# First attention on eight cores: keys moved and scores made by four 64x64 quarters of the array, two head groups per turn of the loops

## The chip, the cores and the metric

The kernel runs on one Trainium2 chip, on all 8 of its cores at once, as one launch without exchange between cores. Each core takes half of one batch's final rows: core c works on batch c // 2 and half c % 2, and both cores of a batch compute the first layer's attention in full. The metric is the device time in microseconds of the slowest core. A core has a matrix engine (PE, whose weight loads are listed apart as PEld), VectorE (DVE), ScalarE (ACT), GpSimd (POOL) and a queue engine for transfers (SP).

## What is computed

Two transformer layers with a modulated norm, an attention and an FFN with weights rounded to a 4-bit grid. The change lies in the first layer's attention, a path attention with 32 heads of 8 channels over 512 tokens:

```python
Mw = jnp.where(strict, jnp.einsum('bhtd,bhsd->bhts', wh, wh) * bh[..., None], 0.0)
rhs = jnp.where(strict, jnp.einsum('bhtd,bhjd->bhtj', wh, kh) * bh[..., None], 0.0)
Bmat = jax.scipy.linalg.solve_triangular(Mw + jnp.eye(t, dtype=Mw.dtype), rhs, lower=True)
qk = jnp.einsum('bhid,bhjd->bhij', qh, kh)
qw = jnp.where(incl, jnp.einsum('bhid,bhtd->bhit', qh, wh), 0.0)
logits = (qk - jnp.einsum('bhit,bhtj->bhij', qw, Bmat)) * SCALE
logits = jnp.where(incl, logits, -1e+30)
p = jax.nn.softmax(logits, axis=-1)
o = jnp.einsum('bhij,bhjd->bhid', p, vh)
```

In words: each token reflects all earlier keys of its head a little further, and a query meets the keys as moved by all tokens up to its own.

## The kernel before

Tokens are taken in 64 chunks of 8. The 32 heads form two groups (r = 0, 1) of 16 heads, so that a group's 16 x 8 channels fill 128 partitions. `start` projects, `sweep` works out within each chunk what its 8 tokens do (`seen`, `lg`), and `path_attention`, which the change touches most, then goes through the chunks. `order` is chunk 0 of group 0, chunk 0 of group 1, chunk 1 of group 0 and so on, 128 steps n; each engine runs one loop over n, written out by hand, and engines meet through counting semaphores alone.

For one step n, chunk i of group r:

- PE, `scores(n)`: the matmul at L688 moves the keys of all earlier tokens (`z`, 128 channels x 8i columns) past this chunk with the block-diagonal weights `bdh`, into the bank `ps_z[n % 2]`; the matmul at L694 makes the scores of the chunk's 8 queries of 16 heads against the same columns with `bdq`, into `ps_s[n % 3]`. All data are fp32; the trace lists each fp32 matmul as two weight loads and two matmul records. Both weights are block diagonal: 16 blocks of 8 x 8 on the diagonal of 128 x 128.
- ACT: copies the moved keys back (`z`, L753), then the exponential with the sum of the row (L758).
- DVE, `largest(n)`: copies the chunk's own 8 columns `lg` into the bank (L784), then takes the maximum (L786).
- PE, `turn(n - 2)`: transposes the probabilities two steps back, one 128 x 128 tile per 128 columns (L703); DVE, `copy_turned(n - 2)`, copies them to `probT` (L643).
- Every four chunks of a group PE, `values`, multiplies `probT` with `v` in pieces of 32 columns (L719); it waits for the turned copies of these four chunks. Every eight chunks DVE, `extract`, reads the output bank (L792, L796).
- From step 64 to step 117 DVE also does one step of rounding FFN weights per n (`weight_step`).

POOL builds `bdh` and `bdq` four chunks at a time (`blocks_of`, L648) when the chunks that used the buffer are done; DVE builds the very first two. `scores(n)` waits for the copy of the keys of step n - 2 and, ahead of L694, for the exponential of step n - 3.

Of the kernel before, what the change touches and what calls it, by code (L numbers as in the profile page):

```python
# [21 lines left out]
P = 128  # L22
# [4 lines left out]
D = 128  # L27
# [5 lines left out]
H0, HD, REP = 32, 8, 2  # L33
HG = P // HD
NG = H0 // HG
C = 8
# [151 lines left out]
def start(nc, a, keep):  # L188

    with ExitStack() as ctx:  # L190
# [36 lines left out]
        CONV = (0, 2, 1, 3)  # L227
        HALF = 3 * D

        with nc.Block() as block:  # L230
            @block.sync
            def _(sp):
                sp.dma_start(keep["x"][:], a["x"]).then_inc(x_in, 16)
                sp.dma_start(cond[:], a["cT"]).then_inc(cond_in, 16)
                sp.dma_start(wmod[:, 0, 0:HALF], a["wmod"][:, 0, 0:HALF]).then_inc(wmod_in[0], 16)
# [4 lines left out]
                sp.dma_start(wmod[:, 0, HALF:], a["wmod"][:, 0, HALF:]).then_inc(wmod_in[1], 16)  # L240
                sp.dma_start(wmod[:, 1, :], a["wmod"][:, 1, :]).then_inc(wmod_in[2], 16)
                for n in LATER:
                    sp.dma_start(keep[n][:], a[n]).then_inc(keep["later_in"], 16)

            @block.gpsimd
            def _(pool):
# [22 lines left out]

                pool.wait_ge(keep["later_in"], 16 * len(LATER))  # L270
                for g in range(NG):
                    nc.gpsimd.tensor_copy(keep["seen"][g][:, C:2 * C, :], last(keep["diag8"][:], NCH)).then_inc(keep["cleared"], 1)
                    nc.gpsimd.memset(keep["pairs"][g][:, :, :, 1, :], 0.0).then_inc(keep["cleared"], 1)

            @block.tensor
            def _(pe):
                def modulation(k):
                    layer, half = k // 2, k % 2
                    if k:
                        pe.wait_ge(wmod_in[min(k, 2)], 16)  # L280
                        pe.wait_ge(mod_copied, k)
                    nc.tensor.matmul(pm[:, 0:HALF], cond_wide[:, layer, :], wmod[:, layer, half * HALF:(half + 1) * HALF],
                                     start=True, stop=True).then_inc(mod_done, 1)
# [53 lines left out]
            def _(act):  # L337
                def copy_mod(k):
                    act.wait_ge(mod_done, k + 1)
                    nc.scalar.copy(keep["mod"][:, k // 2, k % 2 * 3:k % 2 * 3 + 3, :].rearrange("p a b -> p (a b)"),  # L340
                                   pm[:, 0:HALF]).then_inc(mod_copied, 1)

# [92 lines left out]
def sweep(nc, keep):  # L435
# [7 lines left out]
    with ExitStack() as ctx:  # L443
# [23 lines left out]
        with nc.Block() as block:  # L467
# [67 lines left out]
            def _(pe):  # L535
# [15 lines left out]
                def logits(pair, g):  # L551

                    j = C - 2 - 2 * pair
                    pe.wait_ge(met[g], 2 * pair + 2)
                    for i in range(C - 1, j - 1, -1):
                        ins = nc.tensor.matmul(ps_l[g][:, j:j + 2, :].rearrange("p c n -> p (c n)"),
                                               keep["row_pick"][:, C - 1 - i:C - 1 - i + P],
                                               pairs[g][:, pair % 2, i, :, :].rearrange("p c n -> p (c n)"),
                                               start=(i == C - 1), stop=(i == j))
                    ins.then_inc(logits_done[g], 1)  # L560

                pe.wait_ge(keep["cleared"], NG * BCH + 2 * NG)
                for s in range(C):
# [10 lines left out]
def path_attention(nc, keep):  # L574
# [6 lines left out]
    with ExitStack() as ctx:  # L581
        m = Names(nc, ctx, "path")
        seen, lg, z = keep["seen"], keep["lg"], keep["z"]
        v = [keep["v"][:, :, r, :] for r in range(NG)]
        bdq, bdh = ([[m.sb(f"{n}{r}{k}", [P, BCH, P]) for k in range(2)] for r in range(NG)] for n in ("bdq", "bdh"))
        prob = keep["prob"]
# [59 lines left out]
        def blocks_of(eng, src, dst, k):  # L646

            return eng.tensor_tensor(  # L648
                dst[:].rearrange("p c (h d) -> p c h d", d=HD),
                src[:, :, k * BCH:(k + 1) * BCH].rearrange("p d c -> p c d").unsqueeze(2).broadcast_to([P, BCH, HG, C]),  # L650
                keep["same"][:].rearrange("p (h d) -> p h d", d=HD).unsqueeze(1).broadcast_to([P, BCH, HG, HD]), ALU.mult)

        with nc.Block() as block:
# [20 lines left out]
            def _(pe):  # L674
                def scores(n):
# [20 lines left out]

# [10 lines left out]
                def values(r, kb):  # L707
# [7 lines left out]
                    for j in range(tiles(last_chunk)):  # L715
                        rows = min(P, size(last_chunk) - j * P)
                        for hq in range(HG // QH):
                            q0 = hq * QH * HD
                            ins = nc.tensor.matmul(ps_o[q0:q0 + QH * HD, (r * OCH + at) * QH * C:(r * OCH + at + BCH) * QH * C]  # L719
                                                   .rearrange("p (c f) -> p c f", c=BCH),  # L720
                                                   v[r][0:rows, j, q0:q0 + QH * HD],
                                                   probT[r][kb % 2][0:rows, j, :, hq * QH * C:(hq + 1) * QH * C],
                                                   start=(j == 0), stop=(j == tiles(last_chunk) - 1))
                    ins.then_inc(pv_done, 1)

                def spread_sums(r):
                    pe.wait_ge(rd_ready, r + 1)
                    pe.wait_ge(z_copied, z_before(S))
                    nc.tensor.matmul(ps_z[r][:], keep["same"][:], rdiag[:].rearrange("p c i -> p (c i)"),
                                     start=True, stop=True).then_inc(r_done, 1)  # L730

                for n in range(END):
                    if n < S:
                        scores(n)
                    if LT <= n < S + LT:
                        turn(n - LT)
                    if n in values_at:
                        values(*values_at[n])
                    for r in range(NG):
                        if n == group_end[r] + 1:  # L740
                            spread_sums(r)

            @block.scalar
            def _(act):
                for n in range(S):
                    r, i = order[n]
                    col = r * NCH + i
                    if moves_z(i):
# [3 lines left out]

                        nc.scalar.copy(z[r][(i + 1) % 2][:, 0:C * i], ps_z[n % 2][:, 0:C * i]).then_inc(z_copied, 1)  # L753
                    act.wait_ge(max_done, n + 1)
                    if i >= BCH:
# [6 lines left out]
            def _(vec):  # L762
# [56 lines left out]
                blocks_of(nc.vector, seen[0][:, 0:C, :], bdq[0][0], 0).then_inc(first_ready, 1)  # L819
                for n in range(END):  # L820
                    if n < S:
                        largest(n)
                    if LT <= n < S + LT:
                        copy_turned(vec, n - LT)
                    if n >= S // 2:
                        weight_step(n - S // 2)
                    if n in extract_at:
                        extract(extract_at[n])
                    for r in range(NG):
                        if n == group_end[r]:  # L830
                            invert_sums(r)
                        if n == group_end[r] + 3:
                            divide(r)

# [444 lines left out]
def program(nc, a, out):  # L1279

    with ExitStack() as ctx:
        k = Names(nc, ctx, "keep")
        keep = {n: k.sb(n, SHAPES[n]) for n in ("x", "ident", "same") + LATER}
        keep["mod"], keep["att"], keep["x_own"] = k.sb("mod", [P, LAYERS, 6, D]), k.sb("att", [P, NG, T]), k.sb("x_own", [P, OT, D])
        keep["later_in"], keep["stored"] = k.sem("later_in"), k.sem("stored")
        keep["power"], keep["power_set"] = k.sb("power", [P, TT]), k.sem("power_set")
        keep["norm"] = {n: k.sem(n) for n in ("counted", "var_ready", "more_ready", "centred", "spread_ready", "inv_ready")}
# [83 lines left out]
```

## Time and profile before

| | |
|---|---|
| runs shown | 487.25, 487.4, 486.25 us (median 487.25) |
| the profiled execution | 486.96 us, its span 485.1 us |
| spans of the eight cores | 478.1 to 485.1 us |
| busy over the span: PE, PEld, DVE, ACT, POOL | 397.6, 249.7, 363.1, 185.7, 171.9 us |
| first attention's loops | about 114 to 324 us of the span |

### The profile page before, as it was taken

How to read it: one execution, taken by the hardware profiler on the slowest of the kernel's cores; microseconds unless marked ns; L12 is line 12 of the kernel's file. 1: busy time of each engine (PE TensorE's matmuls, PEld its weight loads, DVE VectorE, ACT ScalarE, POOL GpSimd, SP SyncE). 2: the span in 40 equal slices, each digit the busy share in tenths (PEclk: the TensorE clock that was granted, in tenths of full speed). 3: DMA queues.
4: the chain of work that ended last, by engine and by line, in shares of the span. 5: the costliest groups of instructions: out<-in, count | busy, mean ns of one | idle time of the engine just before them, and what ended most of it. 6: DMA issues, size and time to landing. Idle time of an engine off the chain costs nothing. (4 is left out here: it accounts for less than half of the span.)

```text
span 485.1 us, 6793 instructions; the slowest of 8 cores (478.1 to 485.1 us)
## 1 busy us (share of the span) xinstructions
PE 397.6 (82%) x2274; PEld 249.7 (51%) x2274; DVE 363.1 (75%) x793; ACT 185.7 (38%) x538; POOL 171.9 (35%) x149
## 2 busy tenths in 40 slices
PE   1757777755999899889999999986676998999785
PEld 0222444424888778566566555544354544555533
DVE  4779899998467887979989788684895455665474
ACT  1183000031446666444554554531211246656120
POOL 6950466725767675505552365001001000000000
PEclk9995699987559999989999999996679899999959
DMA  6900000000000000000000000000000000000000
GB/s 177 292 29 1 0 1 1 0 0 1 1 1 1 1 1 1 3 0 1 1 1 2 1 0 1 2 1 0 0 0 3 0 0 1 0 1 1 1 2 11
DMA packets 3750, 6.62 MB, mean 14 GB/s; under 512 B 1611, under 2 KB 2635, under 8 KB 3499
## 3 DMA queue, kind: packets, MB, share of 16 engines
q1 hardware_dynamic: 3603, 5.92, 4.0%
q0 software_dynamic: 112, 0.26, 0.3%
q8 instruction: 19, 0.31, 0.3%
q14 instruction: 16, 0.13, 0.1%
HBM read 6.05 MB, written 0.13 MB: 13 GB/s over the span
## 5 line engine op out<-in xcount | busy, mean ns | idle before, releaser
L758 ACT ACTIVATE keep_prob<-path_s,path_nmax 128x8 f32<-128x8 f32 (+42 forms) x128 | 61.4, 479 | 86.3 <-DVE path_nmax L786 84.6
L688 PE MATMUL path_z<-keep_z,path_bdh 128*128 128x8 f32 (+61 forms) x248 | 84.1, 424 | 6.0 <-DVE path_bdq L648 6.0
L694 PE MATMUL path_s<-keep_z,path_bdq 128*128 128x8 f32 (+62 forms) x252 | 84.4, 420 | 0.0
L648 POOL TENSOR_TENSOR path_bdh<-keep_seen,keep_same 128x512 f32<-128x512 f32 x31 | 49.0, 1580 | 86.2 <-PE path_s L694 76.4
L703 PE MATMUL path_t<-keep_ident,keep_prob 128*128 128x128 f32 x320 | 61.0, 289 | 6.1 <-ACT keep_prob L758 5.9
L643 DVE COPY keep_probT<-path_t 128x128 f32<-128x128 f32 (+3 forms) x128 | 61.5, 481 | 0.4 <-PE path_t L703 0.4
L703 PEld LDWEIGHTS path_t<-keep_ident,keep_prob 128*128 128x128 f32 x320 | 45.8, 156 | 30.5 <-issue 12.7
L694 PEld LDWEIGHTS path_s<-keep_z,path_bdq 128*128 128x128 f32 x252 | 50.5, 219 | 15.9 <-issue 8.6
L786 DVE TENSOR_REDUCE path_nmax<-path_s 128x1 f32<-128x8 f32 (+42 forms) x128 | 54.9, 429 | 4.4
L648 POOL TENSOR_TENSOR path_bdq<-keep_seen,keep_same 128x512 f32<-128x512 f32 x31 | 50.6, 1634 | 0.0
L688 PEld LDWEIGHTS path_z<-keep_z,path_bdh 128*128 128x128 f32 x248 | 43.4, 219 | 13.3 <-issue 6.3
L753 ACT COPY keep_z<-path_z 128x8 f32<-128x8 f32 (+61 forms) x124 | 45.0, 363 | 12.3 <-PE path_z L688 12.2
L784 DVE COPY path_s<-keep_lg 128x8 f32<-128x8 f32 x128 | 21.1, 164 | 36.8 <-PE path_s L694 35.5
L541 PE MATMUL sweep_v<-keep_probT,keep_same 128*128 128x512 f32 (+7 forms) x64 | 30.5, 606 | 19.2 <-DVE keep_probT L474 19.2
L524 POOL TENSOR_TENSOR sweep_kprod<-keep_moved,keep_w 128x64 f32<-128x64 f32 (+6 forms) x14 | 18.9, 1347 | 36.8 <-SPq L467 19.8
L719 PE MATMUL path_o<-keep_probT,keep_v 128*32 128x128 f32 (+3 forms) x640 | 26.8, 287 | 4.0 <-DVE keep_probT L643 3.9
L1204 POOL COPY att_wide<-att_rinv 128x256 f32<-128x256 f32 x8 | 3.2, 400 | 74.0 <-DVE att_rinv L1239 74.0
L1185 ACT ACTIVATE att_prob<-att_s,att_nmax 128x512 f32<-128x512 f32 x32 | 21.8, 686 | 19.7 <-DVE att_nmax L1235 19.7
L1235 DVE TENSOR_REDUCE att_nmax<-att_s 128x2 f32<-128x1024 f32 x16 | 19.5, 1222 | 8.8 <-PE att_s L1100 8.8
L541 PEld LDWEIGHTS sweep_v<-keep_probT,keep_same 128*128 128x128 f32 x64 | 11.7, 220 | 27.9 <-DVE keep_probT L474 20.2
L758 ACT ACTIVATION_READ_ACCUMULATOR keep_prob<-path_s,path_nmax 128x1 f32 x128 | 25.0, 195 | 0.0
L511 ACT COPY keep_z<-keep_moved 128x512 f32<-128x512 f32 x4 | 4.1, 1136 | 52.7 <-DVE keep_moved L496 52.7
(213 smaller groups left out, 649.2 us busy)
## 6 DMA issues: line engine op xcount, KB each, us to landing
keep_wqkvT<-in_wqkvT SPq DMA_DIRECT2D x1, 1536.0 KB
keep_wg<-in_wg SPq DMA_DIRECT2D x1, 704.0 KB
start_qkvb<-in_qkvb SPq DMA_DIRECT2D x1, 512.0 KB, 6.8
keep_b_v<-in_b_v SPq DMA_DIRECT2D x1, 512.0 KB
keep_woT<-in_woT SPq DMA_DIRECT2D x1, 512.0 KB
start_wmod<-in_wmod SPq DMA_DIRECT2D x2, 192.0 KB, 6.9
start_wmod<-in_wmod SPq DMA_DIRECT2D x1, 384.0 KB, 6.3
keep_wd<-in_wd SPq DMA_DIRECT2D x1, 352.0 KB
```

The source lines that it names most:

```text
L541: ins = nc.tensor.matmul(ps_v[g][:, lo:c0 + BANK, :].rearrange("p c n -> p (c n)"), keep["same"][:], prod[g][:, lo:c0 + BANK, :].rearrange ...
L643: nc.vector.tensor_copy(probT[r][kb % 2][:, 0:j, i % BCH, :], ps_t[n % 2][:, 0:j * P].rearrange("p (j f) -> p j f", f=P))\
L648: return eng.tensor_tensor(dst[:].rearrange("p c (h d) -> p c h d", d=HD), src[:, :, k * BCH:(k + 1) * BCH].rearrange("p d c -> p c d").un ...
L688: nc.tensor.matmul(ps_z[n % 2][:, 0:C * i], bdh[r][i // BCH % 2][:, i % BCH, :], now, start=True, stop=True).then_inc(z_done, 1)
L694: nc.tensor.matmul(ps_s[n % 3][:, 0:C * i], bdq[r][i // BCH % 2][:, i % BCH, :], now, start=True, stop=True).then_inc(s_done, 1)
L703: ins = nc.tensor.transpose(ps_t[n % 2][:, j * P:(j + 1) * P], prob[r][i % BCH][:, j * P:(j + 1) * P], keep["ident"][:])
L719: ins = nc.tensor.matmul(ps_o[q0:q0 + QH * HD, (r * OCH + at) * QH * C:(r * OCH + at + BCH) * QH * C] .rearrange("p (c f) -> p c f", c=BCH ...
L753: nc.scalar.copy(z[r][(i + 1) % 2][:, 0:C * i], ps_z[n % 2][:, 0:C * i]).then_inc(z_copied, 1)
L758: nc.scalar.activation(prob[r][i % BCH][:, 0:size(i)], ps_s[n % 3][:, 0:size(i)], ACT.Exp, bias=nmax[:, col:col + 1], accum_out=rsum[:, co ...
L784: nc.vector.tensor_copy(ps_s[n % 3][:, C * i:size(i)], lg[r][:, C * i:size(i)]).then_inc(own_in, 1)
L786: nc.vector.tensor_reduce(nmax[:, col:col + 1], ps_s[n % 3][:, 0:size(i)], AX_X, ALU.max, negate=True).then_inc(max_done, 1)
L1185: nc.scalar.activation(prob[n % 2][k][:], ps_s[n % 2][:, k, :], ACT.Exp, bias=nmax[:, n, k:k + 1], accum_out=rsum[:, n, k:k + 1]).then_inc ...
```

## The change

The two weights of a chunk keep only the two 64 x 64 blocks on their diagonal: `bdh` and `bdq` are 64 columns wide in place of 128, the upper 64 partitions holding the weights of the upper 8 heads. Each L688 becomes two matmuls, rows 0 to 63 into partitions 0 to 63 and rows 64 to 127 into partitions 64 to 127; each L694 becomes two that cross over, rows 0 to 63 into partitions 64 to 127 and the other way round. So the four matmuls of a chunk use four different 64 x 64 quarters of the array. The scores of the upper heads now lie in the lower half of the partitions; the constants that depend on it (`pick` for `row_pick`, `crossed` for `same` at the division) are made by POOL in `start`, with `same8`, in seven steps one after the other, and `values` takes the other half of the columns of `probT`. The loops of PE and DVE go by pairs n, n + 1 (the same chunk of both groups): first both scores, then both turns, then values; on DVE first both `largest`, then both `copy_turned`, then the rest. ACT copies the keys of both steps ahead of both exponentials.

```diff
-        bdq, bdh = ([[m.sb(f"{n}{r}{k}", [P, BCH, P]) for k in range(2)] for r in range(NG)] for n in ("bdq", "bdh"))
+        bdq, bdh = ([[m.sb(f"{n}{r}{k}", [P, BCH, HALF]) for k in range(2)] for r in range(NG)] for n in ("bdq", "bdh"))
...
+                    lower, upper = slice(0, HALF), slice(HALF, P)
                     if moves_z(i):
-                        nc.tensor.matmul(ps_z[n % 2][:, 0:C * i], bdh[r][i // BCH % 2][:, i % BCH, :], now,
-                                         start=True, stop=True).then_inc(z_done, 1)
+                        for rows in (lower, upper):
+                            ins = nc.tensor.matmul(ps_z[n % 2][rows, 0:C * i], bdh[r][i // BCH % 2][rows, i % BCH, :], now[rows, :],
+                                                   start=True, stop=True)
+                        ins.then_inc(z_done, 1)
                     if n >= 3:
 
                         pe.wait_ge(exp_done, n - 2)
                     if i:
-                        nc.tensor.matmul(ps_s[n % 3][:, 0:C * i], bdq[r][i // BCH % 2][:, i % BCH, :], now,
-                                         start=True, stop=True).then_inc(s_done, 1)
+                        for rows, heads in ((upper, lower), (lower, upper)):
+                            ins = nc.tensor.matmul(ps_s[n % 3][rows, 0:C * i], bdq[r][i // BCH % 2][heads, i % BCH, :], now[heads, :],
+                                                   start=True, stop=True)
+                        ins.then_inc(s_done, 1)
...
-                for n in range(END):
-                    if n < S:
-                        scores(n)
-                    if LT <= n < S + LT:
-                        turn(n - LT)
-                    if n in values_at:
-                        values(*values_at[n])
...
+                for pair in range(0, END, NG):
+                    both = range(pair, min(pair + NG, END))
+                    for n in both:
+                        if n < S:
+                            scores(n)
+                    for n in both:
+                        if LT <= n < S + LT:
+                            turn(n - LT)
+                    for n in both:
+                        if n in values_at:
+                            values(*values_at[n])
```

PE's rows around chunk 48 of both groups before (`z`, `s`, `t`, `o` in a name are the banks of moved keys, scores, turned tiles and output; the number is the bank):

```order
L688 MATMUL path_z0<-keep_z00,path_bdh00 128x384
L694 MATMUL path_s0<-keep_z00,path_bdq00 128x384
L703 MATMUL path_t0<-keep_ident,keep_prob03 128x128 x3
L688 MATMUL path_z1<-keep_z10,path_bdh10 128x384
L694 MATMUL path_s1<-keep_z10,path_bdq10 128x384
L703 MATMUL path_t1<-keep_ident,keep_prob13 128x128 x3
L719 MATMUL path_o<-keep_probT01,keep_v 32x128 x12
L688 MATMUL path_z0<-keep_z01,path_bdh00 128x392
```

and now:

```order
L703 MATMUL path_z0<-keep_z00,path_bdh00 64x384 x2
L711 MATMUL path_s0<-keep_z00,path_bdq00 64x384 x2
L703 MATMUL path_z1<-keep_z10,path_bdh10 64x384 x2
L711 MATMUL path_s1<-keep_z10,path_bdq10 64x384 x2
L721 MATMUL path_t0<-keep_ident,keep_prob03 128x128 x3
L721 MATMUL path_t1<-keep_ident,keep_prob13 128x128 x3
L738 MATMUL path_o<-keep_probT01,keep_v 32x128 x12
L703 MATMUL path_z0<-keep_z01,path_bdh00 64x392 x2
```

The four matmuls of a pair are eight of half the rows and half the columns of weights, both groups' scores stand ahead of both groups' turns, and the values of group 0 still follow the second turn.

VectorE's rows at the same chunk before (`lg` to the bank, maximum, turned copy, a step of rounding):

```order
L784 COPY path_s0<-keep_lg0 128x8
L786 TENSOR_REDUCE path_nmax<-path_s0 128x1
L643 COPY keep_probT01<-path_t0 128x3x128
L101 TENSOR_SCALAR path_grid<-path_grid 88x512
L784 COPY path_s1<-keep_lg1 128x8
L786 TENSOR_REDUCE path_nmax<-path_s1 128x1
L643 COPY keep_probT11<-path_t1 128x3x128
L103 TENSOR_TENSOR path_xn<-path_xn,path_grid 88x512
```

and now:

```order
L813 COPY path_s0<-keep_lg0 128x8
L815 TENSOR_REDUCE path_nmax<-path_s0 128x1
L813 COPY path_s1<-keep_lg1 128x8
L815 TENSOR_REDUCE path_nmax<-path_s1 128x1
L656 COPY keep_probT01<-path_t0 128x3x128
L656 COPY keep_probT11<-path_t1 128x3x128
L103 TENSOR_SCALAR path_grid<-path_grid 88x512
L105 TENSOR_TENSOR path_xn<-path_xn,path_grid 88x512
```

The copy that PE's values of group 0 wait for (`probT01`) now follows both maxima, and two steps of rounding stand one behind the other.

## Rows read from the trace of the kernel before

**Rows 1.** The profile page, its first line.
```profile
span 485.1 us, 6793 instructions; the slowest of 8 cores (478.1 to 485.1 us)
```

**Rows 2.** Four stretches: length, busy PE, PEld, DVE, ACT, POOL (instructions), clock, DMA.
```profile
118.80:147.00 28.20, 27.66 (x160) 24.65 (x160) 15.88 (x78) 12.57 (x74) 21.70 (x15) 0.50 0.00 1
147.00:190.30 43.30, 40.34 (x355) 33.86 (x348) 33.72 (x122) 28.24 (x117) 28.18 (x20) 1.00 0.01 2
190.30:302.10 111.80, 106.00 (x753) 68.00 (x752) 98.13 (x224) 55.87 (x163) 52.40 (x37) 0.98 0.00 1
302.10:323.60 21.50, 20.57 (x165) 12.17 (x167) 15.27 (x33) 11.30 (x28) 0.00 (x0) 1.00 0.00 1
```

**Rows 3.** Waits between 118.8 and 323.6 us: in total, times, longest.
```profile
DVE path_s L784 <- PE path_s L694: 35.5, 48, 1.8
```

**Rows 4.** Timeline of PE, one chunk of 472 columns: start, length, what.
```profile
301.10 0.96 PE L688 MATMUL path_z<-keep_z,path_bdh 128*128 128x472 f32 x2
301.90 0.95 PE L694 MATMUL path_s<-keep_z,path_bdq 128*128 128x472 f32 x2
302.69 0.60 PE L703 MATMUL path_t<-keep_ident,keep_prob 128*128 128x128 f32 x4
303.13 0.57 PE L688 MATMUL path_z<-keep_z,path_bdh 128*128 128x480 f32 x1
```

**Rows 5.** Timeline of PE at three places with pieces or full arrays.
```profile
253.46 0.86 PE L719 MATMUL path_o<-keep_probT,keep_v 128*32 128x128 f32 x24
254.25 0.93 PE L688 MATMUL path_z<-keep_z,path_bdh 128*128 128x392 f32 x2
...
324.94 1.13 PE L729 MATMUL path_z<-path_rdiag,keep_same 128*128 128x512 f32 x2
...
420.55 1.13 PE L1100 MATMUL att_s<-att_kT,att_qT 64*128 64x512 f32 x4
421.61 1.08 PE L1122 MATMUL att_o<-att_probT,att_v 128*64 128x256 f32 x8
```

**Rows 6.** Timeline of PE's weight loads around values of one group.
```profile
154.23 0.16 PEld L719 LDWEIGHTS path_o<-keep_probT,keep_v 128*32 128x32 f32 x8 [0.17 <-issue]
154.59 0.30 PEld L688 LDWEIGHTS path_z<-keep_z,path_bdh 128*128 128x128 f32 x2 [0.20 <-issue]
```

**Rows 7.** Timeline of DVE, one chunk of 184 columns.
```profile
166.19 0.17 DVE L784 COPY path_s<-keep_lg 128x8 f32<-128x8 f32 x1
166.39 0.35 DVE L786 TENSOR_REDUCE path_nmax<-path_s 128x1 f32<-128x184 f32 x1
166.66 0.42 DVE L643 COPY keep_probT<-path_t 128x256 f32<-128x256 f32 x1
167.00 0.17 DVE L784 COPY path_s<-keep_lg 128x8 f32<-128x8 f32 x1
```

**Rows 8.** Timeline of PE, one chunk of 24 columns at 1.2 GHz.
```profile
122.94 0.46 PE L688 MATMUL path_z<-keep_z,path_bdh 128*128 128x24 f32 x2
123.22 0.60 PE L694 MATMUL path_s<-keep_z,path_bdq 128*128 128x24 f32 x2
123.65 0.45 PE L703 MATMUL path_t<-keep_ident,keep_prob 128*128 128x128 f32 x1
123.90 0.46 PE L688 MATMUL path_z<-keep_z,path_bdh 128*128 128x24 f32 x2
```

**Rows 9.** Timeline of DVE, the first two blocks of weights.
```profile
114.40 2.33 DVE L648 TENSOR_TENSOR path_bdh<-keep_seen,keep_same 128x512 f32<-128x512 f32 x1 [0.32 <-PEq L467]
116.65 2.23 DVE L648 TENSOR_TENSOR path_bdq<-keep_seen,keep_same 128x512 f32<-128x512 f32 x1
```

**Rows 10.** Busy time by engine, columns as in rows 2, in two later stretches.
```profile
205.00:208.40 3.40, 1.64 (x29) 0.91 (x28) 3.33 (x9) 1.60 (x7) 0.59 (x1) 1.00 0.00 0
208.40:211.80 3.40, 3.40 (x23) 2.31 (x23) 2.04 (x5) 1.36 (x4) 0.00 (x0) 0.50 0.00 0
```

**Rows 11.** The profile page, group of POOL's products in the sweep.
```profile
L524 POOL TENSOR_TENSOR sweep_kprod<-keep_moved,keep_w 128x64 f32<-128x64 f32 (+6 forms) x14 | 18.9, 1347 | 36.8 <-SPq L467 19.8
```

More of the change, by code:

```diff
@@ L34 @@
 HG = P // HD
+HALF = P // 2
+HH8 = HG // 2
 NG = H0 // HG
@@ L227, in start @@
         CONV = (0, 2, 1, 3)
-        HALF = 3 * D
+        MODS = 3 * D
         with nc.Block() as block:
@@ L270, in _ @@
                 pool.wait_ge(keep["later_in"], 16 * len(LATER))
+                pool.wait_ge(same_in, 16)
+                place = Steps(pool, keep["placed"])
+                place(nc.gpsimd.memset(keep["pick"][:], 0.0))
+                for lo, hi in ((0, HALF), (HALF, P)):
+                    other = HALF - lo
+                    place(nc.gpsimd.tensor_copy(keep["pick"][lo:hi, other:other + HALF + C], keep["row_pick"][lo:hi, lo:hi + C]))
+                    place(nc.gpsimd.tensor_copy(keep["same8"][lo:hi, :], keep["same"][lo:hi, lo:hi]))
+                for lo, hi in ((0, HALF), (HALF, P)):
+                    other = HALF - lo
+                    place(nc.gpsimd.tensor_copy(keep["crossed"][:, lo:hi], keep["same"][:, other:other + HALF]))
                 for g in range(NG):
@@ L281, in modulation @@
                         pe.wait_ge(mod_copied, k)
-                    nc.tensor.matmul(pm[:, 0:HALF], cond_wide[:, layer, :], wmod[:, layer, half * HALF:(half + 1) * HALF],
+                    nc.tensor.matmul(pm[:, 0:MODS], cond_wide[:, layer, :], wmod[:, layer, half * MODS:(half + 1) * MODS],
                                      start=True, stop=True).then_inc(mod_done, 1)
@@ L728, in spread_sums, with keep_moved @@
                     pe.wait_ge(z_copied, z_before(S))
[L729 removed]
+                    nc.tensor.matmul(ps_z[r][:], keep["crossed"][:], rdiag[:].rearrange("p c i -> p (c i)"),
                                      start=True, stop=True).then_inc(r_done, 1)
[L732 to L741 removed]
+                for pair in range(0, END, NG):
[9 more added lines that the diff above has]
+                            values(*values_at[n])
+                        for r in range(NG):
+                            if n == group_end[r] + 1:
+                                spread_sums(r)
             @block.scalar
             def _(act):
[L745 removed]
+                def keep_moved(n):
                     r, i = order[n]
[L747 removed]
                     if moves_z(i):
@@ L753, in _ @@
                         nc.scalar.copy(z[r][(i + 1) % 2][:, 0:C * i], ps_z[n % 2][:, 0:C * i]).then_inc(z_copied, 1)
+                for n in range(S):
+                    r, i = order[n]
+                    col = r * NCH + i
+                    if n % NG == 0:
+                        for k in range(n, n + NG):
+                            keep_moved(k)
                     act.wait_ge(max_done, n + 1)
@@ L819, in _ @@
                 blocks_of(nc.vector, seen[0][:, 0:C, :], bdq[0][0], 0).then_inc(first_ready, 1)
[L820 to L833, printed above, removed]
+                for pair in range(0, END, NG):
+                    both = range(pair, min(pair + NG, END))
+                    for n in both:
+                        if n < S:
+                            largest(n)
+                    for n in both:
+                        if LT <= n < S + LT:
+                            copy_turned(vec, n - LT)
+                    for n in both:
+                        if n >= S // 2:
+                            weight_step(n - S // 2)
+                        if n in extract_at:
+                            extract(extract_at[n])
+                        for r in range(NG):
+                            if n == group_end[r]:
+                                invert_sums(r)
+                            if n == group_end[r] + 3:
+                                divide(r)
 def project_out0(nc, keep):
```

18 lines of the change are left out of this document (11 added, 7 removed).

## The prediction, made before the changed kernel was run

> **What bounds the kernel now.** I read the views from the whole to one chunk: the span, the busy times by stretch, the waits, then single rows.
>
> The profiled execution took 486.96 us for a span of 485.1 [rows 1], so 1.86 us lie around the span, and it stands 0.3 us below the median of 487.25; the sum is made against 486.96. A measurement of this kernel can tell about 0.3% (1.5 us) from no change.
>
> The change works in the first attention, from 114.4 to 323.6 us. Cut in four stretches [rows 2]: A (118.8 to 147.0, granted clock 0.50, that is 1.2 GHz), B (147.0 to 190.3), C (190.3 to 302.1, where VectorE also rounds FFN weights) and D (302.1 to 323.6). PE is busy for 93 to 98% of each. But VectorE is no small second: its busy time is 15.88, 33.72, 98.13 and 15.27 us, so it is idle for 12.3, 9.6, 13.7 and 6.2, together 41.8. Of this 35.5 us are waits of the copy of `lg` for the scores of PE [rows 3]. That is the ceiling: a PE of no cost at all could give back about 42 us here, not the half of PE's time that the diff suggests, because VectorE reads every score and copies every turned tile.
>
> How close the two are is seen in a chunk without values. On PE at 472 columns z starts at 301.10, s at 301.90, the turns at 302.69, the next z at 303.13 [rows 4]: 0.80 each, or 1.69 ns per column, and 0.11 per turned tile. On VectorE, where nothing ends before it, a chunk of 184 columns takes 166.19 to 167.00, 0.81 us: 0.20 for the copy, 0.27 for the maximum, 0.34 for the turned copy [rows 7]. PE's own bill for that chunk is 2 x 0.31 + 2 x 0.11 = 0.84. So in B they run side by side, and PE leads only where chunks grow or values come between.
>
> **The change, part by part.**
>
> *Quarters.* Moves and scores of a chunk become four fp32 matmuls of 64 rows and 64 columns, in four different quarters of the array. Do such pieces run together? Three rows say yes for the parts. In the later attention four matmul records of 64 rows and 512 columns, two row halves, take 1.13 us, as long as the two records of one full matmul of 512 columns (L729), and the next begins 1.06 after the first; the values' 24 records of 32 columns, 12 matmuls of 128 moving columns, begin at 253.46 and are followed at 254.25, in 0.79 us, where one after another would take 12 x 0.216 = 2.6 [rows 5]. Row halves together and column quarters together are shown; both at once are not. I take all four together: z and s of a chunk cost 1.69 ns per column in place of 3.38. The other bound is that only two run together: then a chunk costs what it does now.
>
> *Change of shape.* From turns to values and back to z the weight loader stands 0.17 and 0.20 us without a releaser [rows 6]. Today that happens at the values alone, twice in eight chunks. After the change every pair of chunks goes from quarters to turns and back: 0.4 us per pair. The pair order is what keeps this from being 0.8.
>
> *Pairs.* VectorE takes largest, largest, copy, copy. PE's values of group 0 wait for the turned copy of a chunk whose copy now stands behind both maxima of the same pair; before, a whole chunk of PE work lay between. What waits behind these values on PE is the next z, and behind that VectorE. For B (196 columns, two tiles): VectorE 0.48 + 0.48 + 0.33 = 1.29 until the copy is done, values 0.53 (two thirds of the 0.79 above), change of shape 0.2, quarters 0.33, and 0.15 behind the stream until s is there (0.95 recorded for a stream of 0.79 in rows 4): 2.5, where VectorE is through with its pair at 1.63. So 0.9 us of idle per four pairs, and some 0.5 at the values of group 1, which only lengthen PE's pair. In C two rounding steps (about 1.2) fill most of this gap; I take 0.5. There too the two rounding steps of a pair stand back to back, the second waiting for the first: a dependent start on VectorE lies 0.04 behind the end (copy to maximum), an independent one 0.08 before it [rows 7], so 0.12 x 27 = 3 us.
>
> *Smaller block weights.* VectorE builds the first two blocks alone, in 2.33 and 2.23 us, and PE waits for them [rows 9]. Half as wide, they should take half: -2.2. Bounds 0 (the time is fixed cost) and 4.6 (all of it).
>
> *Seven more POOL steps in the first stage:* POOL waits 19.8 us after its last work there, and a step of its sweep takes 1.35 us on average [rows 11]; seven of these are 9.4, so they hide. Cost 0; without that cover up to 9.4.
>
> **The sum.**
> - First blocks: -2.2.
> - A: today 0.96 us per chunk at 1.2 GHz, of which z and s 0.71 and the turn 0.25 [rows 8], with only 24 columns: it is set by loading weights, not by columns. Half as many columns per load, several quarters at once: 0.2 to 0.35 for z and s; a pair 2 x 0.28 + 2 x 0.25 + 0.4 = 1.45 in place of 1.92, over 13.5 pairs -6.3, plus the value waits (3 x 0.4), less faster later chunks: I take -6. Bounds 0 and -12.3 (all idle of VectorE).
> - B: 18.5 pairs. PE 0.66 + 0.43 + 0.4 = 1.49, VectorE 1.63. The idle that stays: 1.4 in each of 4.6 groups of four pairs, 6.5 of 9.6. -3. Bounds +4 and -9.6.
> - C: PE at 368 columns 1.24 + 0.76 + 0.4 and 0.5 of values, 2.9 per pair; VectorE 98.13 / 27 = 3.63. VectorE sets the pace. In place of 13.7 idle stand 3.5 (seven value waits of 0.5), 3 of dependent steps and 2.5 of clock (below): -5 (4.7). Bounds +3 and -13.7.
> - D: five pairs at 488 columns; PE 1.65 + 0.88 + 0.4 = 2.9, today 4.1 (a chunk is 2.03 in rows 4), so 6 less; one value wait (B's 0.9 grown with the columns to some 2) and the values and the tail as now: -2.5. Bounds 0 and -6.2.
>
> Together -18.7: 486.96 - 18.7 = 468.3, said as **468 us**.
>
> **The clock.** PE will wait more. The rows show what that can do: from 205.0 to 208.4 PE was busy 1.64 of 3.40 us behind VectorE, and from 208.4 to 211.8 the granted clock was 0.50, VectorE busy only 2.04 [rows 10]. In C the new PE is needed 2.9 of 3.63 us, and less around the four places where VectorE reads the output; I allow one such fall at each: a pair that needs 5.6 us of PE at 1.2 GHz (worked out in rival 3) in place of 3.63 loses 3.4 x (1 - 3.63 / 5.6) = 1.2 in 3.4 us, of which PE's slack afterwards may take back half: 4 x 0.6, about 2.5.
>
> **The rivals.**
> 1. *The quarters take turns* (0.10). z's two quarters come from different row halves and write one bank, as do s's two. The row halves of rows 5 write two banks, the column quarters of rows 5 share their rows; no row shows two row halves in one bank. If the halves exclude each other there, z runs beside s at best, a chunk keeps 3.38 ns per column, and the change of shape comes on top: B 2.45 per pair against 2.34 now (+2), C 4.1 against 4.14 (0), A -3, first blocks -2.2, D +1: 485. The Trainium skill speaks for this rival: "TensorEngine Tiling (Array Packing)", Restrictions and Gotchas, says that different row tiles cannot use the same PSUM bank at the same time and that software has to see to it. By that rule the time would be the 485 of this rival; no row of this trace shows it.
> 2. *The pairs give it back* (0.14). Every pair, not only those with values, holds PE until VectorE has copied, or the copies of z ahead of both exponentials hold ScalarE. For it: in B PE and VectorE are level (1.49 and 1.63). Against it: in C and D ScalarE is busy half the time [rows 2]. If each pair of B and D loses 0.3 more and each of C 0.15, that is 7 + 4 more: 479.
> 3. *The clock stays low* (0.12; the other side). The columns streamed per chunk halve, so PE may stay at 1.2 GHz behind 147 us, or fall to it again and again in C. At that level a pair takes 3.3 in B (2.34 now) and 5.6 in C (4.14 now). Over all of B, C and D that is 18 + 39 + 8 = +65 in place of -10.5, so it is slower once more than a quarter of these stretches runs at 1.2 GHz; a third of them gives about 493. Against it: when PE is slow it is again what all wait for, and PE rows were full in such stretches before the clock rose [rows 2, 10].
>
> **The numbers.** Forecast (455 to 476) 0.62, rival 1 0.10, rival 2 0.14, rival 3 0.12, anything else 0.02. Up to 484 lie the forecast, rival 2, part of rival 1 and the faster end of rival 3; below 454 most of the idle of VectorE would have to go. So 454 to 484. Faster by over 0.3%: 0.62 + 0.14 + 0.05 and the rest, 0.81; within 0.3%: 0.06; slower: 0.13.
>
> **What would show it.** Right: the path stage is 18 to 20 us shorter; L703 (moves) and L711 (scores) of one chunk in the changed kernel begin within a few hundredths of a us of each other; VectorE is busy over 92% of C and its wait for the scores falls from 35.5 to some 15 us; at pairs with values of group 0 PE waits for the turned copy. Wrong: the two quarters of z one after the other (rival 1), waits of VectorE spread over all pairs (rival 2), a granted clock of 0.5 after chunk 30 beyond single short falls (rival 3), or first blocks that still take over 2 us.

## The result, and the profile of the changed kernel

The changed kernel takes 468.4 us, the median of four runs; without the one in which a die ran at a lower clock (486.5 us) it is 467.6, and all times and ratios below leave such runs out, while the expectations name some medians with them (468.4, 481.2, 511.6). Against the kernel before the ratio is 0.9604, with a 95% interval of 0.9573 to 0.9636. The profiled execution took 469.21 us:

```profile
span 467.2 us, 7801 instructions; the slowest of 8 cores (459.4 to 467.2 us)
```

The 17.9 us that are gone from the span of [rows 1] lie in the attention. I cut it where VectorE takes the maximum of step 0, 27, 64 and 118 and where the last division ends, in both kernels. Busy time by engine in the changed kernel, columns as in [rows 2]:

```profile
116.50:139.00 22.50, 20.41 (x274) 12.47 (x274) 15.82 (x80) 14.42 (x79) 12.78 (x16) 0.50 0.01 2
139.00:179.40 40.40, 35.32 (x493) 21.36 (x492) 31.68 (x117) 27.77 (x114) 15.20 (x19) 0.91 0.01 2
179.40:288.60 109.20, 90.48 (x977) 47.48 (x980) 97.43 (x225) 57.04 (x164) 31.57 (x36) 0.92 0.01 2
288.60:313.40 24.80, 19.50 (x228) 10.21 (x220) 20.37 (x39) 10.43 (x26) 0.00 (x0) 1.00 0.01 2
```

The kernel before, cut at the same steps (against [rows 2] the first stretch ends 2.2 us later, the third is 0.1 longer, and the last takes in the tail up to 330.9):

```profile
119.00:149.20 30.20, 29.80 (x181) 26.27 (x182) 16.84 (x82) 13.85 (x80) 23.43 (x16) 0.54 0.00 1
149.20:190.30 41.10, 38.14 (x328) 32.17 (x328) 32.60 (x116) 26.96 (x111) 26.24 (x18) 1.00 0.01 2
190.30:302.20 111.90, 106.10 (x753) 68.00 (x752) 98.23 (x224) 55.97 (x163) 52.40 (x37) 0.98 0.00 1
302.20:330.90 28.70, 25.00 (x206) 13.91 (x204) 20.66 (x40) 11.21 (x28) 0.00 (x0) 0.95 0.01 1
```

I call the four stretches A to D, as the prediction does. A gave 7.7 us, B 0.7, C 2.7, D 3.9. PE's busy time fell by 33 us, VectorE's by 3, and in C VectorE is busy 89% of the time, PE 83%: there the pace has passed to VectorE.

Do the four quarters run together? PE's timeline, start, length, what; "x2" and "x4" are records of one line that follow each other:

```profile
281.65 0.61 PE L703 MATMUL path_z<-keep_z,path_bdh 64*64 64x464 f32 x2
281.66 0.61 PE L711 MATMUL path_s<-keep_z,path_bdq 64*64 64x464 f32 x2
282.09 0.56 PE L703 MATMUL path_z<-keep_z,path_bdh 64*64 64x464 f32 x2
282.10 0.56 PE L711 MATMUL path_s<-keep_z,path_bdq 64*64 64x464 f32 x2
282.48 0.56 PE L703 MATMUL path_z<-keep_z,path_bdh 64*64 64x464 f32 x2
282.49 0.56 PE L711 MATMUL path_s<-keep_z,path_bdq 64*64 64x464 f32 x2
282.87 0.56 PE L703 MATMUL path_z<-keep_z,path_bdh 64*64 64x464 f32 x2
282.88 0.56 PE L711 MATMUL path_s<-keep_z,path_bdq 64*64 64x464 f32 x2
283.37 1.09 PE L721 MATMUL path_t<-keep_ident,keep_prob 128*128 128x128 f32 x8
284.39 0.61 PE L703 MATMUL path_z<-keep_z,path_bdh 64*64 64x472 f32 x2
```

Two quarters of moves and two of scores begin within 0.03 us, the four that complete the same fp32 matmuls 0.44 behind them, and the next two fours follow every 0.39: about 0.79 us for moves and scores of a chunk, where [rows 4] had 1.6. The pair takes 2.74 from 281.65 to 284.39: two chunks of 0.79, eight turned tiles of 0.11, and what is left, 0.29, for the change of shape there and back.

The first blocks on VectorE, with [rows 9] half as wide:

```profile
114.07 1.22 DVE L661 TENSOR_TENSOR path_bdh<-keep_seen,keep_same 128x256 f32<-128x256 f32 x1 [0.33 <-PEq L479]
115.23 1.12 DVE L661 TENSOR_TENSOR path_bdq<-keep_seen,keep_same 128x256 f32<-128x256 f32 x1
```

And the waits of the whole stretch, in total, times, longest:

```profile
DVE path_s L813 <- PE path_s L711: 23.3, 27, 1.8
...
PE path_o L738 <- DVE keep_probT L656: 19.9, 16, 2.5
```

VectorE's wait for scores fell from the 35.5 of [rows 3] only to 23.3, and PE has a new one: 16 times the values of group 0 wait for a turned copy. One of them, on PE and then on VectorE:

```profile
257.12 1.09 PE L721 MATMUL path_t<-keep_ident,keep_prob 128*128 128x128 f32 x8
260.64 1.10 PE L738 MATMUL path_o<-keep_probT,keep_v 128*32 128x128 f32 x28 [2.42 <-DVE keep_probT L656]
```
```profile
258.29 0.16 DVE L813 COPY path_s<-keep_lg 128x8 f32<-128x8 f32 x1
258.48 0.60 DVE L815 TENSOR_REDUCE path_nmax<-path_s 128x1 f32<-128x424 f32 x1
258.99 0.16 DVE L813 COPY path_s<-keep_lg 128x8 f32<-128x8 f32 x1
259.19 0.60 DVE L815 TENSOR_REDUCE path_nmax<-path_s 128x1 f32<-128x424 f32 x1
259.70 1.28 DVE L656 COPY keep_probT<-path_t 128x512 f32<-128x512 f32 x2
...
262.82 0.17 DVE L813 COPY path_s<-keep_lg 128x8 f32<-128x8 f32 x1 [1.05 <-PE path_s L711]
```

The turned tiles were ready at 258.2 (257.12 + 1.09), their copies stand behind two maxima, the values begin at 260.64, and the next pair's scores come so late that VectorE in turn waits 1.05. In a stretch with an earlier such wait the clock follows (busy time by engine, as above):

```profile
191.00:194.40 3.40, 1.51 (x10) 0.83 (x10) 3.29 (x10) 1.75 (x6) 0.21 (x1) 1.00 0.00 0
194.40:197.80 3.40, 2.04 (x28) 1.16 (x32) 2.81 (x7) 1.17 (x4) 0.00 (x0) 0.50 0.00 0
197.80:201.20 3.40, 3.40 (x26) 1.83 (x22) 1.93 (x6) 1.82 (x6) 0.00 (x0) 0.50 0.00 0
```

PE was busy 1.51 of 3.40 us, then the granted clock was 0.50 for 6.8 us. There are three such falls in C on this core, 17 us together.

### The profile page after: what moved, and what is told of

The parts are those of the page before. It is cut to its first block and busy times, and to the rows that moved or that the text cites. A ratio compares the mean times of both kernels' runs of the same rounds, so it can differ in the third digit from the quotient of the medians.

```text
span 467.2 us, 7801 instructions; the slowest of 8 cores (459.4 to 467.2 us)
## 1 busy us (share of the span) xinstructions
PE 364.3 (78%) x2774; PEld 200.9 (43%) x2774; DVE 357.5 (77%) x793; ACT 187.3 (40%) x538; POOL 128.8 (28%) x156
## 5 line engine op out<-in xcount | busy, mean ns | idle before, releaser
L711 PE MATMUL path_s<-keep_z,path_bdq 64*64 64x8 f32 (+62 forms) x504 | 80.9, 435 | 7.7 <-ACT keep_prob L787 7.5
L703 PE MATMUL path_z<-keep_z,path_bdh 64*64 64x8 f32 (+61 forms) x496 | 74.9, 429 | 3.8 <-DVE path_bdq L661 3.8
L661 POOL TENSOR_TENSOR path_bdh<-keep_seen,keep_same 128x256 f32<-128x256 f32 x31 | 27.4, 883 | 115.5 <-PE path_s L711 105.7
L656 DVE COPY keep_probT<-path_t 128x128 f32<-128x128 f32 (+3 forms) x128 | 56.5, 482 | 0.6 <-PE path_t L721 0.2
L721 PE MATMUL path_t<-keep_ident,keep_prob 128*128 128x128 f32 x320 | 54.5, 304 | 0.7 <-DVE keep_probT L656 0.7
L721 PEld LDWEIGHTS path_t<-keep_ident,keep_prob 128*128 128x128 f32 x320 | 36.3, 150 | 27.8 <-issue 14.5
L738 PE MATMUL path_o<-keep_probT,keep_v 128*32 128x128 f32 (+3 forms) x640 | 29.4, 308 | 19.9 <-DVE keep_probT L656 19.9
L703 PEld LDWEIGHTS path_z<-keep_z,path_bdh 64*64 64x64 f32 x496 | 31.9, 158 | 30.0 <-issue 20.7
L813 DVE COPY path_s<-keep_lg 128x8 f32<-128x8 f32 x128 | 20.8, 162 | 24.1 <-PE path_s L711 23.3
L711 PEld LDWEIGHTS path_s<-keep_z,path_bdq 64*64 64x64 f32 x504 | 30.8, 157 | 16.8 <-ACT keep_prob L787 15.8
L738 PEld LDWEIGHTS path_o<-keep_probT,keep_v 128*32 128x32 f32 (+3 forms) x640 | 16.9, 118 | 30.0 <-DVE keep_probT L656 23.9
L661 POOL TENSOR_TENSOR path_bdq<-keep_seen,keep_same 128x256 f32<-128x256 f32 x31 | 27.7, 895 | 0.0
```

Source lines behind the costliest of these rows:

```text
L656: nc.vector.tensor_copy(probT[r][kb % 2][:, 0:j, i % BCH, :], ps_t[n % 2][:, 0:j * P].rearrange("p (j f) -> p j f", f=P))\
L661: return eng.tensor_tensor(dst[:].rearrange("p c (h d) -> p c h d", d=HD), src[:, :, k * BCH:(k + 1) * BCH].rearrange("p d c -> p c d").un ...
L703: ins = nc.tensor.matmul(ps_z[n % 2][rows, 0:C * i], bdh[r][i // BCH % 2][rows, i % BCH, :], now[rows, :], start=True, stop=True)
L711: ins = nc.tensor.matmul(ps_s[n % 3][rows, 0:C * i], bdq[r][i // BCH % 2][heads, i % BCH, :], now[heads, :], start=True, stop=True)
L721: ins = nc.tensor.transpose(ps_t[n % 2][:, j * P:(j + 1) * P], prob[r][i % BCH][:, j * P:(j + 1) * P], keep["ident"][:])
L813: nc.vector.tensor_copy(ps_s[n % 3][:, C * i:size(i)], lg[r][:, C * i:size(i)]).then_inc(own_in, 1)
```

## Experiments

The theory was: four quarters together are the gain; what B and C fell short by is the wait of the values behind the pair order, and the clock falls behind those waits. The rivals: a good part of the gain is the pair order; the waits and falls cost nothing, because VectorE sets the pace.

**The pairs alone.** The kernel before, with the three loops by pairs of the change and nothing else.

> The kernel before with the loops by pairs alone; moves and scores stay full-array matmuls with blocks of 128 columns. My account (the gain is the four quarters running together, the pair order only costs): TensorE still sets the pace and now waits for the turned copy at the values of group 0 as well, 16 times by 0.3 to 0.8 us, so 5 to 12 us slower than before: 492 to 499 us. Rival (a good part of the gain comes from the pair order, which lets two chunks of either group overlap): faster than before, 478 to 485 us. The first two blocks stay at 2.3 and 2.2 us by both.

Measured: 511.3 us, ratio 1.0501 (1.0485 to 1.0517). The rival falls; my account (5 to 12 us) was right in kind and less than half of the size. Two groups of instructions from the profile (busy, mean ns, idle before):

```profile
L794 DVE COPY path_s<-keep_lg 128x8 f32<-128x8 f32 x128 | 21.1, 165 | 51.2 <-PE path_s L694 50.6
...
L719 PE MATMUL path_o<-keep_probT,keep_v 128*32 128x128 f32 (+3 forms) x640 | 28.7, 302 | 22.9 <-DVE keep_probT L643 22.9
```

The values wait 22.9 us for turned copies. Steps 64 to 95 take 76.8 us, where the kernel before took 62.0, at a mean clock of 0.87, so lower clock behind those waits is likely part of the loss.

**The quarters alone.** The changed kernel with the loops of before (`for n in range(END): scores(n); turn(n - LT); values; ...`).

> The changed kernel with the loops of before: quarters, but chunk after chunk instead of pairs of chunks. By the prediction's price of 0.4 us for a change of shape from quarters to turns and back, 62 more of them cost 25 us of TensorE, of which VectorE hides what lies in the weight-rounding stretch: A and B 8 to 13 us longer, less 4 for the value waits that go away, 473 to 478 us. By the rows of the changed kernel (turn to next quarter 0.20 in place of 0.11, quarter to turn about 0.1 more) a change of shape costs 0.2 for both ways, 12 us of TensorE, mostly in the shade of VectorE, and the waits of the values for the turned copies (19.9 us) shrink to the 4 of before: 463 to 469 us.

Measured: 479.3 us, ratio 0.9828 (0.979 to 0.9866), just above the first expectation, but neither named the main reason. Busy time of the slowest core in steps 0 to 26, 27 to 63, and 64 to 117:

```profile
115.60:141.70 26.10, 24.97 (x282) 13.71 (x282) 17.29 (x81) 14.14 (x80) 12.86 (x16) 0.51 0.01 2
141.70:193.10 51.40, 51.13 (x477) 21.98 (x476) 34.56 (x115) 28.37 (x111) 15.13 (x19) 0.62 0.01 2
193.10:297.50 104.40, 89.33 (x979) 40.58 (x977) 95.14 (x225) 56.54 (x165) 31.00 (x36) 0.95 0.01 2
```

C is 4.8 us shorter than in the changed kernel: the values wait 6.8 us in place of 19.9, and 10 us of it in place of 17 lie at the lower clock. A is 3.6 longer, which fits the second change of shape in each pair (0.27 us each, at 1.2 GHz). In B the clock stays at 1.2 GHz until 181 us, and B takes 51.4 where the changed kernel took 40.4.

**Values one pair later.** The changed kernel with

```
-        values_at = {pos[r, k * BCH + BCH - 1] + LT + 1: (r, k) for r, k in v_blocks}
+        values_at = {pos[r, k * BCH + BCH - 1] + LT + 2: (r, k) for r, k in v_blocks}
```

and the reading of the output two steps later (but for the last). The values of both groups now stand in the same pair.

> The changed kernel with the values of group 0 (and the reading of the output) one pair of chunks later, so that the turned copy is long done. Theory one (what B and C fell short by is the wait of the values for the turned copies behind both maxima, and the clock falls that follow these waits): TensorE's wait for turned copies falls from 19.9 us to under 4, VectorE's wait for scores from 24 to 10 to 14, the clock falls between 190 and 235 us go or become fewer, and the time is 458 to 463 us. Theory two (these waits lie off the path, since VectorE sets the pace, and the clock falls come from TensorE having too little work there whatever the order): within 1.5 us of 468.4, with the same falls.

Measured: 455.7 us, ratio 0.9352 (0.932 to 0.9385), which on the 486.8 of the kernel before in that session is the 455.3 of the later expectations; theory one, a little better than expected. The clock falls became fewer, as it said: 3 to 10 us of C at the lower clock, depending on the core, in place of 14 to 20.

```profile
DVE path_s L813 <- PE path_s L711: 11.1, 15, 1.5
...
PE path_o L738 <- DVE keep_probT L656: 0.3, 1, 0.3
```

**The waits filled with work.** Ahead of the values of group 0, in chunks 32 to 47 of the changed kernel:

```
+                    if r == 0 and 8 <= kb < 12:
+                        for _ in range(8):
+                            nc.tensor.matmul(ps_o[...], keep["ident"][:], keep["ident"][:], start=True, stop=True)
```

> The changed kernel with eight more matmuls of 128 columns (1.7 us at full clock) ahead of the values of group 0 in chunks 32 to 47, where TensorE waits 1.8 to 2.5 us for the turned copy; they write columns of the output that the values then write anew, so the result is as before. Theory one (the three falls of the granted clock between 194 and 232 us come from these idle stretches and cost about 0.7 us per 3.4 us of lower clock): granted clock 1.00 there, the stretch of weight rounding 3 to 4 us shorter, 464 to 466 us. Theory two (the falls cost nothing because VectorE sets the pace there and takes it back): clock 1.00, time within 1.5 us of 468.4. Theory three (TensorE's own work of the pair, not its idle time, decides): the falls stay and the time is 468 to 470.

Measured: 464.0 us, ratio 0.9533 (0.9517 to 0.9549). Theory one. Steps 64 to 95 on the slowest core (length, busy time by engine, clock):

```profile
177.00:233.80 56.80, 50.40 (x585) 30.12 (x586) 53.71 (x133) 31.51 (x98) 15.76 (x18) 1.00 0.01 2
```

The changed kernel's core took 62.6 for them, at a mean clock of 0.86. The values still wait there, 1.7 us of the wait now being matmuls, so the 5.8 us are the price of the falls: 1.2 per 3.4 us at 1.2 GHz. The other cores bear this out: all eight take 56.7 to 56.8 in the filled kernel; in the changed one six cores with 17 us at the lower clock take 62.6 to 63.1, two with 10 us take 59.9 and 60.2. On five cores a fall came back behind step 96, where nothing is filled in (47.6 to 48.5 us in place of 46.6), which is why the whole gained only 3.6.

**Rounding steps apart.** The kernel with values later, and in VectorE's pair:

```
                         if LT <= n < S + LT:
                             copy_turned(vec, n - LT)
+                        if n >= S // 2:
+                            weight_step(n - S // 2)
                     for n in both:
-                        if n >= S // 2:
-                            weight_step(n - S // 2)
```

> The kernel with values one pair later (455.3 us over its undisturbed runs), and in each pair a rounding step of the FFN weights behind each of the two turned copies, in place of both steps behind both copies, so that no step stands right behind the one it depends on. Theory one (the prediction's term: a dependent start on VectorE costs 0.12 us more than an independent one, 27 times, and VectorE is all but full in this stretch): the weight-rounding stretch is 2 to 3 us shorter, 452 to 453.5 us. Theory two (the later second copy holds TensorE's next turn or the order makes no difference): 455 us or more.

Measured: 450.9 us, ratio 0.9276 (0.9246 to 0.9307). Theory one: steps 64 to 95 and 96 to 117 take 53.6 and 42.6, together 96.2 us, where most cores of the kernel with values later take 99.0 (55.1 and 43.9).

```profile
174.40:228.00 53.60, 47.23 (x534) 24.93 (x532) 52.02 (x133) 31.50 (x98) 15.39 (x18) 0.97 0.01 2
228.00:270.60 42.60, 40.35 (x452) 20.71 (x452) 41.70 (x93) 25.48 (x66) 15.54 (x18) 1.00 0.01 2
```

VectorE is now busy 97% of it. A fall of the clock no longer costs anything here: two cores had one of 3.4 us in steps 64 to 95, six had none, and all took 53.5 to 53.6. This version beats both kernels: 36 us faster than before and, by the ratios, 16 faster than the change. The effect is plain in the stretch alone: averaged over the cores the span fell by only 1.4 us (448.7 to 447.3), and the rest of the 4.8 between the times is that the slowest core stands less far from the others.

**Scores alone in quarters.** The changed kernel with one full-array matmul and 128-column blocks for the moves.

> The changed kernel with quarters for the scores alone; the keys are moved by one full-array matmul with blocks of 128 columns again, and the pairs stay. Theory one (a full array has nothing idle that two quarters could use, so only four quarters together halve the cost, 0.79 us for moves and scores of 472 columns): two quarters of scores take as long as one full matmul did, changes of shape come on top, so no gain over the pairs alone: 511 to 522 us. Theory two (each matmul of half the rows and half the columns is cheaper by itself): half of the way from the pairs alone (511.6) to the changed kernel (468.4), about 490 us.

Measured: 533.5 us, ratio 1.0959 (1.0906 to 1.1012). Theory one, and dearer than the 511 to 522 that it said: the clock stays at 1.2 GHz for 55 to 61 us from 115 on, and A and B take 36 and 60 us where the pairs alone took 31 and 42. PE's timeline:

```profile
324.85 0.92 PE L704 MATMUL path_z<-keep_z,path_bdh 128*128 128x448 f32 x2
325.70 0.97 PE L711 MATMUL path_s<-keep_z,path_bdq 64*64 64x448 f32 x4
326.60 1.02 PE L704 MATMUL path_z<-keep_z,path_bdh 128*128 128x448 f32 x2
```

The full matmul holds PE 0.85, the two quarters 0.90, each with the change of shape that follows it: two quarters alone are no cheaper than the whole array.

**Full array, pairs, values later.** The pairs alone, with the values and the reading of the output placed as in the third experiment.

> The kernel before with the loops by pairs and the values one pair later, all matmuls on the full array: the fourth corner beside the pairs alone (511.6), the quarters alone (481.2) and both with values later (455.3). Theory one (the 25 us that the pairs alone cost come from the values that wait for turned copies, 22.9 us of TensorE, while TensorE sets the pace): back to 484 to 491 us, TensorE's wait for turned copies under 3 us. Theory two (the pair order costs by itself on the full array): over 500 us. By theory one the quarters are worth 30 to 35 us at this order, and the order alone nothing.

Measured: 483.1 us, ratio 0.9939 (0.9916 to 0.9961). Theory one: PE's wait for turned copies is gone, and the order with late values is even worth 3 us by itself. VectorE still waits for PE:

```profile
DVE path_s L794 <- PE path_s L694: 27.4, 41, 2.6
...
PE path_o L719 <- DVE keep_probT L643: 0.3, 1, 0.3
```

At this order the quarters are worth 28.6 us by the two ratios (0.9939 and 0.9352 of 487), a little less than the 30 to 35 expected.

**Work ahead of the first chunk.** The kernel with values later and `stay_awake(nc, keep, ps_o, 2)`, two full-array matmuls of 512 columns, ahead of PE's loop.

> The kernel with values one pair later, and two more full-array matmuls of 512 columns ahead of the first chunk, where TensorE waits 3.8 us for the first blocks. Theory one (the granted clock stays at 1.2 GHz in the first chunks because TensorE did little before them, and the higher clock, once granted, lasts): the first 27 steps take 17 to 18 us in place of 20.4, 450 to 453 us. Theory two (the work of these chunks themselves leaves the clock at 1.2 GHz, whatever came before): within 1.5 us of 455.3, the same 24 to 27 us of lower clock.

Measured: 453.7 us, ratio 0.9342 (0.9303 to 0.9381), no different from 0.9352. Theory two in the time. In the trace the low clock began 2 to 14 us after the first chunk, and then lasted 10 to 24 us. On the slowest core steps 0 to 26 took 19.9 us in place of 20.4; on the one core where it began after 14 us they took 17.2, theory one's figure, but the slowest core counts. The cores also show what lower clock costs in B (steps 27 to 63): 36.0 us on the core that had none there, 37.6 to 39.7 on those with 4 to 11 us of it, about a third of a us for each.

**Quarters in the old order, filled.** The second experiment with four more matmuls of 128 columns ahead of the values of chunks 8 to 31 (the wait for the reading of the output now stands ahead of them).

> The quarters alone, in the chunk order of before (481.2 us, granted clock 0.50 for 55 to 68 us from about 114 us on), with four more full-array matmuls of 128 columns ahead of the values of both groups in chunks 8 to 31, into columns of the output that the values then write anew: 12 times four, 1.7 us each at 1.2 GHz and 0.87 at 2.4. Theory one (what the quarters alone lose against the changed kernel between 140 and 193 us is the lower clock, which lasts because four quarters at once stream few columns, and the added columns end it): the clock rises before 160 us, steps 27 to 63 take under 45 us in place of 48 to 52, 472 to 477 us. Theory two (the clock stays where it was whatever is added, or the loss is TensorE's own work in that order): the added work comes on top, 486 to 492 us.

Measured: 480.0 us, ratio 0.9885 (0.9779 to 0.999), which does not separate it from the 0.9828 without the filling; neither expected time came. The clock did rise earlier, at 141 to 143 us in place of 169 to 182, and the one core whose clock then stayed at 1.00 took 44.9 us for steps 27 to 63, in spite of 32 added matmuls of 0.22 (6.9 us):

```profile
143.60:188.50 44.90, 42.21 (x544) 24.43 (x544) 32.28 (x116) 26.70 (x111) 15.30 (x19) 1.00 0.01 2
```

The others fell back once and took 46.4 to 47.8; without the filling the cores took 48 to 52, and in the changed kernel 39.5 to 41. So of the 8 to 11 us that the old order loses in B the lower clock is at least 3. If all of the added work lay on the path it could be the whole; the runs do not separate this from the second change of shape.

## Why the prediction was right, and where its steps were off

The time (468 against 468.4, or 467.6) came out right, and so did the cause of the gain. That it came so close is luck: the sizes of the stretches missed in both directions and cancelled. A and D gave 3.1 us more than said, B and C 4.6 less.

- **Quarters together: right.** Four records begin within 0.03 us and 0.79 replaces 1.6 per chunk; two of the four alone gain nothing. Rival 1 is out. The row halves write one bank at once, each in its own half of the partitions. The Trainium skill's rule that spoke for the rival ("TensorEngine Tiling (Array Packing)", Restrictions and Gotchas) does not hold here as a rule on whole banks; the measurement decides. The Trainium skill's page "PSUM — Partial Sum Buffer", in PSUM bank collisions raise a hardware error, quotes that each bank in each partition is a RAM of its own; with that the trace agrees.
- **First blocks, -2.2: right.** 2.33 and 2.23 became 1.22 and 1.12. The seven POOL steps stayed hidden: the blocks begin at 114.07, before at 114.40, and the cores of one run differ by some 3 us, well under the 9.4 of seven steps.
- **Change of shape, 0.4 a pair: too dear.** It is 0.29 where it can be read at the full clock, which in the five pairs of D makes 0.6 of the 1.4 us that D gave beyond its 2.5. Another 0.7 lies behind the end of the prediction's D: the last division waits 0.62 us for its matmul in place of 1.57, because before the change the granted clock was 0.50 there (327.9 to 334.7) and now it was still 1.00.
- **A, -6: it gave 7.7.** A pair without values took 1.23 (124.32 to 125.55), not 1.45. Over 13.5 pairs that is 3 us, more than the 1.7 beyond the 6.
- **B, -3: it gave 0.7. The clock was left out.** VectorE is idle there for 8.7 us, where the sum left 6.5. A ends 10 us sooner, but the lower clock lasts to 146.6 as before, so it now covers 7.6 us of B. Across the cores of the changed kernel B takes 39.5 us with 4 us of lower clock and 41.0 with 12, 0.2 us for each; the run with work ahead of the first chunk gave 0.34. At these prices 7.6 us cost 1.5 to 2.6, an estimate that covers most of what is missing.
- **C, -5: it gave 2.7. The clock term failed.** Said: four falls of 3.4 us at the output readings, 2.5 in all. There were three falls of 6.8, 6.8 and 3.4 us, behind PE's waits at the values, and they cost 5.8. The price of a fall, 1.2 per 3.4 us, was worked out right; that PE's slack takes back half of it was wrong, and so were the place and the length. The other two terms held. The value waits were said to cost 3.5 and cost 4.3: 103.3 (56.8 and 46.5, the filled kernel on a core without a fall in C) against 99.0 with values later. Dependent rounding steps were said to cost 3 and cost 2.8 (99.0 against 96.2). With values later a fall or two of 3.4 us are left, which cost little: the cores with one have 98.8, those with two 98.9 to 99.0. The three prices are differences from one version to the next, so that they add up to the 109.2 of the changed kernel is no further evidence.
- **Said to be seen.** The path stage 18 to 20 us shorter: 17.2, from the first block to the last division. Over 92% of VectorE in C: 89%. Its wait for scores down to 15: 23.3; the three cores of the filled kernel that had no fall in C have 16.5 to 17.0, so the falls are most of the rest. PE waits at the values of group 0: yes, 16 times, 19.9 us. VectorE's waits are 27 in 128 chunks, not one in each pair, so rival 2 did not happen; rival 3 did in a small part, 17 us of C and 7.6 of B at 1.2 GHz.
- **The pair order as what saves a change of shape** was too simple. With quarters it saves 11 us by the ratios (0.9604 against 0.9828), some of it by what it does to the clock; on the full array it costs 24. All of that cost goes with the place of the values and the lower clock behind their waits: one pair later it is gone.

Not settled: why the clock's first rise waits so long when quarters run in the old order, and how much of the gain with values later comes from the reading of the output, which moved with them. Turning the probabilities in quarters too, which would do away with the change of shape, was not tried: its two row halves would write the same partitions of one bank at once.

## What to carry to other kernels

Count what the second engine needs before a faster engine is valued: here 33 us of saved PE work bought 15 us in the four stretches, because VectorE's own work was soon the limit. When loops are regrouped, look for the one consumer in the group that now sits behind work it doesn't need, and move it a round later; here this, with two dependent steps pulled apart, was worth 16 us, nearly as much again as the 19 of the change. And an engine that gets idle time gets it in lumps: a lump can lower its clock, and the next round pays if the others then have to wait for it.

## What the runs showed of the hardware beyond this

Filling an idle stretch of PE with eight useless matmuls made the kernel faster (467.6 to 464.0), with the granted clock of that stretch at 1.00 in place of 0.86. The same idea ahead of the first chunk bought nothing that can be measured, and in the old order of chunks it raised the clock and gave the time back as work. What a fall of the clock costs depends on whether others wait for PE in it: 17 us at the lower clock cost 5.8 in the changed kernel, while one fall of 3.4 us cost nothing measurable in the version with the steps apart, where VectorE stayed busy for 3.33 us of it.
